# A seam between two layers and the start of a kernel on TensorE, VectorE and ScalarE: loads, banks and side matrices in other places

### What is the reference?

```python
x = x + tanh(g_xattn[0]) * L0_xattn(layernorm(x), ctx)   # 16 heads, only scores >= 12th largest of 120
x = x + tanh(g_ffn[0])   * L0_ffn(layernorm(x))          # one expert (w1, w2, gelu) per sequence
x = x + tanh(g_xattn[1]) * L1_xattn(layernorm(x), ctx, seg)  # compressed kv/q, rotary part, window of 3 keys
x = x + tanh(g_ffn[1])   * L1_ffn(layernorm(x))
# L1_ffn: scale = clip(mean(|w|, axis=1), 1e-5); tern = clip(round(w / scale), -1, 1)
#   h = x @ (tern * scale).T + gate * (x @ v.T @ fast_b.T @ u.T);  r = relu(h)
#   out = (r * r) @ (tern2 * scale2).T
```

### Which lines change?

- Layer 0's four matrices get four staging buffers. SyncE issues the context, Wk, x, Wq, Wv, Wo in this order. Their splits, the constants and the three parts of the first context pass move into stations 0 to 10 of the first turn.
- In layer 0's last turn, the second product of the feed-forward part collects in four PSUM banks, and the outputs 0 to 2 are taken at places NM+13 to NM+15. Turns of ternary tiles are at places 14 and 15 instead of 13, 14, 15. The first three loads of layer 1's matrices are issued after the loads of w1 tiles 2 and 3.
- Layer 1's first x and context are loaded in layer 0, before its last store.
- `lru` and `gsc` are made in layer 1's first turn (stations 8 to 13), by the same instructions. That part is cut from layer 0's functions (its removal is not shown).

```diff
         self.ident16 = sb("ident16", [P, P], F16)
         self.vraw = sb("vraw", [P, NK * RANK])
-        self.gate = sb("gate", [P, 1])
-        self.asum, self.scale = sb("asum", [P, 20]), sb("scale", [P, 20])
-        self.high, self.low, self.inv = sb("high", [P, 20]), sb("low", [P, 20]), sb("inv", [P, NM])
-        self.stage = [sb(f"stage{i}", [P, 2048]) for i in range(2)]
+        self.asum, self.high, self.low = sb("asum", [P, 20]), sb("high", [P, 20]), sb("low", [P, 20])
+        end, self.end = self.end, self.kept
+        self.xin = sb("xin", [P, NT, D])
+        self.cx = sb("cx", [P, D])
+        self.kept, self.end = self.end, end
...
-        wstage = [hx[i][:].bitcast(F32).rearrange("p m n -> p (m n)")[:, 0:NK * D] for i in range(2)]
+        wstage = [hx[i // 2][:].bitcast(F32).rearrange("p m n -> p (m n)")[:, i % 2 * NK * D:(i % 2 + 1) * NK * D]
+                  for i in range(4)]
...
-        TERN_AT = {6: [0], 8: [1], 10: [2], 12: [3], 13: [4], 14: [5], 15: [6, 7]}
+        TERN_AT = {6: [0], 8: [1], 10: [2], 12: [3], 14: [4], 15: [5, 6, 7]}
...
-        bL = [bO, bY]
+        bA = [bM[0], bM[1], bO, bY]
...
-        STAGED = [(io["L0_xattn_Wk"], wk), (io["L0_xattn_Wv"], wv), (io["L0_xattn_Wq"], wq), (io["L0_xattn_Wo"], wo)]
+        STAGED = [(io["L0_xattn_Wk"], wk), (io["L0_xattn_Wq"], wq), (io["L0_xattn_Wv"], wv), (io["L0_xattn_Wo"], wo)]
+        SPLIT_AT = {0: 1, 4: 2, 6: 3, 8: 4}
+
+        FIRST_CONTEXT = {0: CX_AT, 6: K_AT, 10: V_AT}
...
-            for n, (src, _) in enumerate(STAGED):
-                if n >= 2:
-                    sp.wait_ge(s_wlo, n - 1)
-                sp.dma_start(four(wstage[n % 2]), src.rearrange("(k p) n -> p k n", p=P)).then_inc(s_w[n % 2], 16)
+            def load_weight(n):
+                sp.dma_start(four(wstage[n]), STAGED[n][0].rearrange("(k p) n -> p k n", p=P)).then_inc(s_w[n], 16)
...
                     sp.dma_start(b1[:], io["L0_ffn_b1"][c]).then_inc(ld_b1, 16)
-                if b is None:
-                    hold(x_lo, c, 2 * NT)
-                    for n in range(3):
-                        load_split(n)
                 if b is not None:
                     if c is None:
                         sp.dma_start(cx[0:KEYS, :], io["ctx_1024"][b]).then_inc(ld_c, 16)
+                        load_weight(0)
                     hold(res1, b, 0)
                     sp.dma_start(xin[:], x_v[b]).then_inc(ld_x, 16)
+                    if c is None:
+                        for n in range(1, 4):
+                            load_weight(n)
                 if nxt is not None:
...
+                        if b is None and m == 3:
+                            hold(x_lo, c, 2 * NT)
+                            for n in range(3):
+                                load_split(n)
...
+                    sp.wait_ge(s_tern, 6)
+                    sp.dma_start(w1.xin[:], mid_v[0]).then_inc(kept.ld_x, 16)
+                    sp.wait_ge(s_tern, 7)
+                    sp.dma_start(w1.cx[0:KEYS, :], io["ctx_1024"][0]).then_inc(kept.ld_c, 16)
...
+            def weight_high(n):
+                act.wait_ge(s_w[n], 16)
+                nc.scalar.activation(STAGED[n][1][0][:].rearrange("p k n -> p (k n)"), wstage[n], ACT.Copy, scale=WS)\
+                    .then_inc(s_whi, 1)
+
+            def constants():
+                act.wait_ge(s_const, 96)
+                nc.scalar.activation(gt[:], gates[:], ACT.Tanh).then_inc(s_tanh, 1)
+                act.wait_ge(s_setup, 1)
+                for q in (0, 64):
+                    nc.scalar.activation(bow[q:q + 1, :], hp[0][q:q + 1, :], ACT.Copy, scale=WS).then_inc(s_tanh, 1)
...
-                    for n in (CX_AT, K_AT, V_AT):
-                        context(b, n)
+
                 for k in range(STATIONS):
+                    if c is None:
+                        if k in SPLIT_AT:
+                            weight_high(SPLIT_AT[k] - 1)
+                        if k in FIRST_CONTEXT:
+                            context(b, FIRST_CONTEXT[k])
+                        if k == 2:
+                            constants()
                     if c is not None:
...
-            pe.wait_ge(s_setup, 1)
-            pe.wait_ge(s_bias, 4)
-            pe.wait_ge(s_wlo, len(STAGED))
...
+                        bank = bM[t % 2] if b is not None else bA[t]
                         if j < 2:
                             wait(pe, h_read, c, NM - 1 + j)
-                        elif part == 0:
+                        elif part == 0 and b is not None:
                             wait(pe, res2, c, t - 1)
                         for i in range(4 * part, 4 * part + 4):
-                            product(bM[t % 2][:], lambda h: hx[h][:, i, t * P:(t + 1) * P], lambda h: w2x[h][:, i, :], i, NM + 1)
+                            product(bank[:], lambda h: hx[h][:, i, t * P:(t + 1) * P], lambda h: w2x[h][:, i, :], i, NM + 1)
                         if part == 3:
                             wait(pe, b2_lo, c, 1)
-                            mm(bM[t % 2][:], upper[:], b2w[:], start=False, stop=True).then_inc(z_ps.sem, 1)
+                            mm(bank[:], upper[:], b2w[:], start=False, stop=True).then_inc(z_ps.sem, 1)
...
+            def constants():
+                dve.wait_ge(s_const, 96)
+                vec.tensor_scalar(bq[:], bq[:], WS, None, ALU.mult).then_inc(s_bias, 1)
+                vec.tensor_scalar(bk[:], bk[:], WS, None, ALU.mult).then_inc(s_bias, 1)
+                dve.wait_ge(s_tanh, 1)
+                vec.tensor_scalar(gs[:, 0:2], gt[:, 0:2], 1 / WS, None, ALU.mult)
+                vec.tensor_scalar(gs[:, 2:4], gt[:, 2:4], 1 / WS, None, ALU.mult).then_inc(s_bias, 1)
+                dve.wait_ge(s_tanh, 3)
+                dve.wait_ge(s_setup, 1)
+                for q in (0, 64):
+                    ins = vec.scalar_tensor_tensor(bow[q + 32:q + 33, :], hp[0][q:q + 1, :], WS, bow[q:q + 1, :], ALU.mult,
+                                                   ALU.subtract)
+                ins.then_inc(s_bias, 1)
+
+            def weight_low(n):
+                w = STAGED[n][1]
                 dve.wait_ge(s_whi, n + 1)
-                vec.scalar_tensor_tensor(w[1][:].rearrange("p k n -> p (k n)"), wstage[n % 2], WS,
+                vec.scalar_tensor_tensor(w[1][:].rearrange("p k n -> p (k n)"), wstage[n], WS,
                                          w[0][:].rearrange("p k n -> p (k n)"), ALU.mult, ALU.subtract).then_inc(s_wlo, 1)
-            dve.wait_ge(s_bias, 4)
...
-                    if k in (NM + 7, NM + 8, NM + 15):
-                        output({NM + 7: 0, NM + 8: 1, NM + 15: 2}[k])
+                    out_at = (NM + 7, NM + 8, NM + 15) if b is not None else (NM + 13, NM + 14, NM + 15)
+                    if k in out_at:
+                        output(out_at.index(k))
...
-                if c is None:
-                    for n in (CX_AT, K_AT, V_AT):
-                        context(b, n)
                 for k in range(STATIONS):
+                    if c is None:
+                        if k in FIRST_CONTEXT:
+                            context(b, FIRST_CONTEXT[k])
+                        if k in SPLIT_AT:
+                            weight_low(SPLIT_AT[k] - 1)
+                        if k == 2:
+                            constants()
...
+                                                                  sem("diag"), sem("gps"), sem("gt"))
+        u = xo[:, 0, 0:NM * RANK].rearrange("p (m r) -> p m r", m=NM)
+        us = xo[:, 0, NM * RANK:2 * NM * RANK].rearrange("p (m r) -> p m r", m=NM)
+        ones, inv = xo[:, 1, 0:P], xo[:, 1, P:P + NM]
+        diag = [xo[:, 2, j * P:(j + 1) * P] for j in range(4)]
+        bL = [bO, bY]
...
             def load(b):
-                sp.dma_start(cx[0:KEYS, :], io["ctx_1024"][b]).then_inc(ld_c, 16)
-                sp.dma_start(xin[:], x_v[b]).then_inc(ld_x, 16)
+                if b:
+                    sp.dma_start(cx[0:KEYS, :], io["ctx_1024"][b]).then_inc(ld_c, 16)
+                    sp.dma_start(xin[:], x_v[b]).then_inc(ld_x, 16)
...
+                def fast_side(q):
+                    if q == 0:
+                        pe.wait_ge(s_us, 2)
+                    if 2 <= q < 4:
+                        pe.wait_ge(s_ulo, q - 1)
+                    if q < 4:
+                        for k in range(4):
+                            ins = nc.tensor.transpose(bL[q % 2][0:RANK, k * P:(k + 1) * P], us[:, 4 * q + k, :], ident[:])
+                        ins.then_inc(s_ups, 1)
+                    else:
+                        pe.wait_ge(s_ones, 1)
+                        pe.wait_ge(s_diag, 1)
+                        for j in range(4):
+                            ins = mm(bW[:, j * P:(j + 1) * P], ones, diag[j], start=True, stop=True)
+                        ins.then_inc(s_gps, 1)
+
...
                             prepare(i)
+                    if c is None and 9 <= n < 14:
+                        fast_side(n - 9)
...
```

(147 more changed lines are left out.)

3 lines of the change are left out of this document (1 added, 2 removed).

### What did one profiled run look like?

How to read it: one execution, slowest core, us unless ns; L and a number is a source line. 1 busy time by engine, 2 the same in 40 slices (tenths; PEclk the granted TensorE clock), 3 DMA queues, 4 the chain that set the end, 5 groups by cost and what they waited for, 6 DMA issues and landing times.

```text
span 2954.1 us, 45276 instructions
## 1 busy us (share of the span) xinstructions
PE 2602.2 (88%) x15456; PEld 1474.8 (50%) x15456; DVE 1790.0 (61%) x4650; ACT 1505.7 (51%) x4154; POOL 770.4 (26%) x975
## 2 busy tenths in 40 slices
PE   3789999999999999988588989989899898998988
PEld 2545555454646454543364554645546455464453
DVE  3768586767677686847564554645546455464552
ACT  2656474647465564646363443624436344362453
POOL 1807163443527090720110201102011020110200
PEclk8699999999999999999799999999999999999999
DMA  2031312213040403136000000000000000000000
GB/s 85 1 114 34 105 57 85 77 57 104 19 132 12 143 19 115 44 122 213 33 1 18 15 18 11 6 18 15 19 1 16 18 15 19 1 15 18 15 1 15
DMA packets 66901, 134.85 MB, mean 46 GB/s; under 512 B 8074, under 2 KB 9098, under 8 KB 64625
## 3 DMA queue, kind: packets, MB, share of 16 engines
q1 hardware_dynamic: 62032, 123.23, 13.2%
q10 hardware_dynamic: 4224, 8.39, 0.8%
q0 software_dynamic: 416, 0.34, 0.1%
HBM read 106.77 MB, written 16.78 MB: 42 GB/s over the span
## 4 chain that ended last, share of the span: by engine, by line
PE 33%; ACT 8%; DVE 6%; issue 3%; POOL 2%; DMA 0%; POOLq 0%; DVEq 0%; ACTq 0%
ACT l_ex L1452 4%; PE l_bP L1679 2%; PE l_bW L1482 2%; PE l_bT L1631 2%; PE l_bW L1578 2%; PE l_bW L1484 2%; PE l_bW L1483 2%; PE l_bW L1577 2%; PE l_bS L1577 2%; PE l_bS L1578 2%; POOL l_xo L1338 1%; ACT l_pt L1461 1%; PE l_bT L1482 1%; PE l_bT L1502 1%; PE l_bT L1484 1%
## 5 line engine op out<-in xcount | busy, mean ns | idle before, releaser
L466 POOL TENSOR_SCALAR ex<-sc,top 128x120 f32<-128x120 f32 x512 | 360.5, 720 | 352.8 <-DVE top L1018 324.7
L575 ACT ACTIVATE ex<-ex,nb 128x120 f32<-128x120 f32 x512 | 195.7, 383 | 79.7 <-POOL ex L470 77.8
L701 PE MATMUL bM<-w2xh,hxh 128*128 128x512 f16 x512 | 198.9, 388 | 3.7 <-DVE xb L1048 3.7
L1312 POOL TENSOR_TENSOR l_rstd<-l_vare,half 128x1 f32<-128x1 f32 x64 | 41.0, 641 | 610.8 <-DVE l_vare L1749 610.8
L702 PE MATMUL bM<-w2xl,hxh 128*128 128x512 f16 x512 | 198.2, 387 | 0.0
L1452 ACT ACTIVATE l_ex<-l_sc,l_nb 128x120 f32<-128x120 f32 x512 | 195.8, 383 | 4.1
L703 PE MATMUL bM<-w2xh,hxl 128*128 128x512 f16 x512 | 197.3, 385 | 0.0
L470 POOL TENSOR_TENSOR ex<-ex,sc 128x480 f32<-128x480 f32 x128 | 158.1, 1235 | 10.7
L1420 ACT ACTIVATE l_qkth<-l_bT 128x512 f16<-128x512 f32 x128 | 76.5, 598 | 144.8 <-PE l_bT L1631 144.8
L780 PE MATMUL bP<-ident,ex 128*120 128x128 f32 x512 | 86.4, 296 | 58.3 <-ACT pt L584 29.4
L563 ACT ACTIVATE sc<-bS 128x480 f32<-128x480 f32 x128 | 72.8, 569 | 122.9 <-PE bS L703 122.6
(11 more groups left out here) (429 smaller groups left out, 7910.0 us busy)
## 6 DMA issues: line engine op xcount, KB each, us to landing
w1r<-w SPq DMA_DIRECT2D x128, 256.0 KB, 2.7
w2r<-w SPq DMA_DIRECT2D x128, 256.0 KB, 2.7
xin<-x SPq DMA_DIRECT2D x8, 1024.0 KB, 5.7
xb<-xr SPq DMA_DIRECT2D x8, 1024.0 KB, 4.7
mid<-xb ACTq DMA_DIRECT2D x8, 1024.0 KB, 4.4
l_xin<-mid SPq DMA_DIRECT2D x8, 1024.0 KB, 5.5
out<-l_xo SPq DMA_DIRECT2D x8, 1024.0 KB, 4.3
l_stage<-L_ffn_w_fc SPq DMA_DIRECT2D x3, 1024.0 KB, 5.2
```

The source lines that it names most:

```text
L466: ins = nc.gpsimd.tensor_scalar(ex[i % 2][:, j, :], sc[i % NSC][:, j, :], top2[i % NSC][:, j, TOP - 9:TOP - 8], LOWEST, ALU.is_lt, ALU.mult)
L575: ins = nc.scalar.activation(ex[i % 2][:, j, :], ex[i % 2][:, j, :], ACT.Exp, bias=nb[:, i % 2, j:j + 1], scale=EXP0, accum_out=rsum[:, i ...
L701: mm(out, lhs(0), rhs(0), start=(k == 0), stop=False)
```

### How fast was the old version?

| | |
|---|---|
| time, median of 3 | 2958.62 us (2947.45 to 2959.68) |
| profiled execution, its own time | 2955.9 us |
| its span, granted TensorE clock | 2954.1 us, 0.958 |
| TensorE busy | 2602.2 us (88%) |
| VectorE busy | 1790.0 us (61%) |
| ScalarE busy | 1505.7 us (51%) |
| GpSimd busy | 770.4 us (26%) |
| TensorE busy in 0 to 20, 20 to 40, 40 to 60 us | 0.00, 6.96, 7.76 us |
| TensorE busy in 60 to 80, 80 to 100 us | 14.32, 14.89 us |
| TensorE busy in 1360 to 1380, 1380 to 1400 us | 11.96, 17.78 us |
| TensorE busy in 1400 to 1420, 1420 to 1440 us | 12.54, 4.49 us |
| granted clock in those four | 0.83, 0.91, 0.84, 0.50 |

### Faster or slower?

The edit saved 1.2% of the run time.

The changed kernel took 2921.68 us (median of 4 runs, 2919.61 to 2922.10) beside 2959.15 us of the kernel before (median of 4, 2947.45 to 2960.65). The ratio is 0.9883, 95% interval 0.986 to 0.9906: faster by 1.2%. The spans of the profiled executions are 2954.1 and 2920.3 us, 33.8 us apart. The mean granted clock is 0.958 and 0.959, and the busy times hardly move (TensorE 2602.2 and 2601.9 us, VectorE 1790.0 and 1790.3): idle time went, no work.

The account below looks back on a forecast made before the run. The prediction saw chains of waits, with no engine full, at layer 0's start and the passage to layer 1. Savings of 24 + 15 = 39 us from 2958.6 gave 2920 us, range 2904 to 2938.

Parts of the forecast that it names:

- the seam: Passage from layer 0 to layer 1, a chain of waits: 15 + 3 - 4 + 1 = 15 us saved.
- The start saves 24 us: Start of layer 0: x loads second, statistics begin at about 12, first top-k at about 49; saving 24 us (18 to 29).
- All that is saved at the start shifts to the end: Start and layer passage are chains of waits where no engine is full, so time taken off them shifts all that follows.
- 10.1 us of side matrices leave the end of layer 0: End of layer 0: VectorE makes side matrices from 1413.06 to 1423.18 before the last output; 10.1 us leave this path.
- Four accumulators save the 5.02 us wait for a turn of ternary tiles: End of layer 0: with four accumulators TensorE no longer waits for outputs, so the 5.02 us wait mostly goes.
- the two outputs that move to the end add nothing: End of layer 0: two outputs that move to the end add nothing to VectorE's sum.
- Layer 1's wait of 3.07 us for its context goes: Start of layer 1: store and barrier cover the context load, so the 3.07 us wait goes; counted as 3 us.
- The side matrices cost 4 us in layer 1: Layer 1: side matrices come between K pieces whose copies alternate between ScalarE and VectorE; 4 us charged.
- A microsecond from w1's loads: Layer passage: later split loads may return a microsecond or two from w1's loads; counted as 1 us.
- The strongest way to slower: Start and layer passage: lower TensorE clock and waiting in-order queues eat both savings, ending at 2975 us; slower: 0.01.

Follow-up runs that it names:

- start part alone: All of the change outside the passage from layer 0 to layer 1, put on the kernel before; 2929.94 us beside 2953.05, ratio 0.9921.
- seam part alone: Only four banks, side matrices in layer 1 and early loads, on the kernel before with its old start; 2945.24 us beside 2953.05, ratio 0.9968.

### Why was the prediction right, and which of its terms were not?

The forecast was 2920 us (2904 to 2938) and the measured time 2921.68: right in its reason, with two gains at the seam forecast some 3 us too large each and one cost 2 us too large. That the time came within 2 us is in part luck: 39 us were forecast and the two traces lie 33.8 apart, but the 2958.62 us from which the 39 were taken was itself high (13 further executions of the kernel before had a median of 2953.05). The main cause of the gain is that layer 0's first attention no longer stands behind the splits of all four matrices and a whole context pass: the first top-k starts at 48.31 instead of 73.55 us. With the start part alone the kernel took 2929.94 us beside 2953.05 of the kernel before (23.1 us less), with the seam part alone 2945.24 (7.8 less).

- **The start saves 24 us** (statistics at 12, the 28.4 us to the first top-k kept, 9 put in). Right: the statistics began at 12.21, the stretch behind them grew by 7.7 us, 25.2 were saved. The chain hangs on when x arrives: with x loaded behind the four matrices the first top-k came 8.2 us later.
- **All that is saved at the start shifts to the end.** Right within what can be told: 1.4 us of the 25.2 were lost by the end of layer 0's middle, less than that stretch differs between kernels whose start is the same. Inside it the lead fell more at one place and came back in part. Windows of 4 us (start:end, length, busy time of TensorE, its weight loads, VectorE, ScalarE and GpSimd, then the granted clock, DMA share, GB/s), of before and then of after, around the first product with Wo:

```profile
108.00:112.00 4.00, 4.00 (x18) 3.26 (x19) 0.97 (x4) 3.02 (x11) 3.92 (x6) 0.50 0.00 0
112.00:116.00 4.00, 4.00 (x23) 2.58 (x22) 3.69 (x24) 2.34 (x11) 3.74 (x6) 0.88 0.00 0
```

```profile
88.00:92.00 4.00, 4.00 (x12) 1.76 (x13) 3.69 (x23) 1.22 (x5) 3.11 (x4) 0.50 0.00 0
92.00:96.00 4.00, 4.00 (x24) 2.28 (x21) 2.13 (x7) 1.75 (x8) 1.22 (x2) 0.90 0.00 0
```

  Before, the clock had risen from 1.2 to 2.4 GHz by the time the 13 matmuls of that product began (113.39, one each 0.215 us, last start 115.98). After, TensorE was fully busy too, but ten of the 13 still ran at 1.2 GHz (from 88.42, one each 0.43 us, last start 93.19): 4.8 us instead of 2.6. The Trainium skill ("TensorE: Matmul & The Clock Gate", section "Wait — 56ns, not 53.3ns?") gives 426.7 and 215.7 ns from start to start for 512 columns at the two levels; the rows agree. GpSimd, which sets the pace there, waited: its cuts 10 and 11 lie 7.55 us apart (89.99 and 97.54) instead of 5.01 (115.33 and 120.34), and the lead fell from 25.3 to 22.8 us.

  This is not the work of the new start. With the start of before and only the seam changed, the same product began at 1.2 GHz too; with the new start and two banks it ran wholly at 2.4 GHz, and the two cuts lay 5.01 us apart. The first matmul of the product in these two kernels:

```profile
114.83 0.61 PE L692 MATMUL bY<-woh,aoth 128*128 128x512 f16 x1
```

```profile
87.09 0.38 PE L707 MATMUL bY<-woh,aoth 128*128 128x512 f16 x1
```

- **10.1 us of side matrices leave the end of layer 0.** Right: with two banks, but the side matrices moved, the stretch from the first ternary threshold to the last output took 49.1 us against 59.1.
- **Four accumulators save the 5.02 us wait for a turn of ternary tiles, and the two outputs that move to the end add nothing.** Too high: the wait went, but the stretch became only 2.4 us shorter (46.7 us against 49.1 with two banks). Of the missing 2.7 us, 1.3 are the two outputs. With two banks VectorE does them in time in which it waits for ScalarE's sums of magnitudes anyway: the scales of the third group of tiles begin 10.69 us after the first threshold in both kernels, once behind an output and a wait of 0.52 us, once behind a wait of 1.18 us, and at the fourth group the wait grows from 0.93 to 1.58 us. At the end of the layer no such gap is free. The other 1.4 us are new waits for turns of ternary tiles (1.22 and 0.41 us, while one of 1.22 became 0.96), which had been hidden behind the long one. Up to the store of layer 0's result the gain is 3.0 us.
- **Layer 1's wait of 3.07 us for its context goes.** Wrong, and the gain is nil: with the first x and context loaded in layer 1 again TensorE started 8.85 us after the last output, and with the early loads 8.88. TensorE's queue first makes 20 semaphore increments, and these take as long as the load did: with 20 more, its first instruction came 6.14 us after SyncE's first, instead of 3.12. The load only hid them. The chain of waits names what ended last, not what ended just before it.
- **The side matrices cost 4 us in layer 1.** Too high: from TensorE's first instruction of layer 1 to the first rotary product are 36.4 us instead of 34.2. Before the last three of the four K pieces ScalarE has 0.56 + 0.59 + 0.58 us of copies, so they come every 1.67 us instead of every 1.1, and the first part ran in a gap of VectorE (4.25 us of idle time before the first K piece, 2.45 left).
- **A microsecond from w1's loads, which now go ahead of the split loads.** The direction fits, the size stays open. VectorE's wait of 6.87 us for the third w1 tile of the last turn is gone, but most of it comes back as waits for later tiles (4.54 us at one). From VectorE's last attention output of layer 0 to the first ternary threshold the kernel before took 83.5 us and the start part alone, with the same load order, 87.3; the six kernels with the new order took 82.5 to 83.3.

Summed as the forecast did, the seam gave 12.4 + 0 - 2.2 = 10.2 us instead of 15, and the start 25.2 - 1.4 = 23.8 instead of 24; 34.0 instead of 39. The profiled spans are 33.8 apart. The medians are 37.5 apart (2959.15 to 2921.68), but the kernel before alone ranged from 2947.45 to 2960.65 there, and beside the median of 2953.05 of its 13 further executions the gain is 31.4.

The strongest way to slower (denser work that keeps TensorE at its lower clock, and in-order queues that wait for late weights and side-matrix pieces, so that both savings are lost) did not show: the mean granted clock is 0.958 before and 0.959 after, the low clock at the Wo product came with either start, and the side-matrix pieces cost 2.2 us against serial stretches of 25 and 12.

### What carries over to other kernels?

Where the first long chain stands behind the loading and splitting of all operands, load them in the order of use and split each one at the place where it is used: here that brought the first top-k 25.2 us forward. Before crediting a wait at a program border, look for what else stands in the waiting engine's queue, since it may be just as long, and remove both or neither. Count a freed wait only up to the next producer that was hidden behind it. And ask whether work that is moved stood in time that was idle anyway: moved to a full place, it costs its whole length (here 1.3 us for two outputs).

### What did the runs show of the hardware?

- A semaphore increment in TensorE's queue, with no instruction of work between, costs about 0.15 us: 20 of them moved the first matmul by 3.02 us. The profile shows this time only as "issue", and the chain of waits gave it to the DMA of the context as long as that ended last.
- Layer 0's middle, from the first top-k to the first ternary threshold, has no fixed length: it took 1291.2 us in the kernel before, 1292.6 in the changed kernel, 1299.7 with the start part alone, 1294.9 with the seam part alone, 1295.2 with the first loads in layer 1, 1294.2 with 20 more increments, 1290.3 with two banks and 1294.7 with x loaded last. Up to VectorE's last attention output of layer 0, where all eight do the same work, it is 1207.5 to 1212.5 us. The two shortest (1207.5 with two banks, 1207.7 in the kernel before) are the two whose first Wo product ran wholly at 2.4 GHz. The 13 further executions of the kernel before point the same way: the shortest span, 2945.3 us, has a mean granted clock of 0.960, and the longest, 2960.8, one of 0.953. That the clock makes all of the difference isn't shown.
- The sections around the seam repeat better: from the first ternary threshold to the last output 46.7 to 47.1 us in five traces with four banks, and 45.3 from there to layer 1's first rotary product in the four of them without more increments. So what a small change does at a border is read from its own section, and not from the span.
- SyncE's queue held on to its DMA issues when five megabytes were asked for at once: the issue of Wo took 3.96 us and the next context 3.43 in the changed kernel. In the kernel before, with at most two other 1 MB loads under way, a 1 MB issue took 0.37 to 0.50 us. It cost nothing here, as both are needed late.
